# Paired key products, earlier norm vectors, and a new order of work in a decoder layer

### What is the reference?

```python
# B=4 batches of T=256 tokens, C=256 channels, 16 heads of D=16
xx = shift(x) - x                       # token before, minus this one
r, k, v = (x + xx*tm_r) @ Wr.T, (x + xx*tm_k) @ Wk.T, (x + xx*tm_v) @ Wv.T
g = sigmoid((x + xx*tm_g) @ Wg.T)
w = exp(-exp(time_decay))
for t in range(T):                      # per head, state S is 16 x 16
    kv = k_t[:, None] * v_t[None, :]
    o_t = r_t @ (S + u[:, None] * kv)   # u = time_first: the "bonus"
    S = w[:, None] * S + kv
x = layernorm(x + layernorm(o*g @ Wo.T) * ln_w + ln_b)
q, kk = ctx @ Wq.T + bq, ctx @ Wk.T + bk
x = layernorm(x + xm(x, softmax(q @ kk.T)))
gate, up = x @ dequant(gate_W).T, x @ dequant(up_W).T      # 2048 wide
out = layernorm(x + (gelu_tanh(gate) * up) @ dequant(down_W).T)
```

### What does the change do?

- VectorE multiplies the keys into both spread banks with one instruction of twice the size (32 instead of 64).
- The bonus product goes to GpSimd; ScalarE first copies the bank into SBUF. The token differences of batches 1 to 3 go to GpSimd.
- One bit operation in six is fused into the next (18 become 15).
- `wo`, `ln` and the first `xtok` are loaded ahead of the scales; the scale broadcasts are split by weight, and the value parts by quad, with other loads between.
- Two of the four transposed attention tiles live in the space of `ctxT`, so none is rewritten.
- Each engine has a new order. Ahead of the first `up` block stand 38 spreads, 14 projections, 9 sum groups and 2 output products on TensorE (before 18, 8, 4 and 1), and ahead of the last scale product that it needs stand 36 scans and 19 key products on VectorE (before 16 and 16; up to `x2lo` of batch 0, 16 and 17).

```diff
-BIT_OPS = 6
+BIT_OPS = [(0, 0), (0, 1), (0, 2), (1, 0), (1, 2)]
...
-ENGINE_OF = {"weight": ["vector"] * 24, "ilo": ["pool"] * 32}
+ENGINE_OF = {"weight": ["vector"] * 24, "ilo": ["pool"] * 32, "xx": ["vector", "pool", "pool", "pool"]}
...
+        "fin": [56, 100, 159, 199],
...
+        "kv": [19, 24, 29, 34, 38, 42, 47, 50, 54, 58, 63, 68, 73, 78, 83, 88, 92, 98, 104, 121, 125, 143, 148, 152,
+            155, 161, 167, 175, 179, 186, 190, 194],
...
+        "scan": [21, 22, 25, 27, 30, 32, 35, 36, 39, 40, 43, 45, 48, 49, 51, 52, 55, 57, 60, 61, 64, 65, 70, 71, 75,
+            76, 80, 81, 84, 85, 89, 90, 95, 96, 99, 102, 118, 119, 122, 123, 126, 127, 144, 145, 149, 150, 153, 154,
+            157, 158, 163, 164, 168, 170, 176, 178, 182, 183, 188, 189, 191, 192, 195, 197],
...
+        "weight": [31, 37, 46, 69, 77, 79, 93, 103, 106, 107, 108, 109, 111, 113, 114, 115, 129, 135, 136, 137, 138,
+            139, 140, 141],
...
+        "x2lo": [97, 160, 196, 216],
...
+        "gate": [77, 84, 88, 90, 94, 98, 101, 105, 129, 133, 136, 139, 143, 146, 150, 154, 173, 176, 179, 181, 183,
+            185, 187, 190, 202, 204, 206, 208, 210, 212, 214, 216],
...
+        "proj": [0, 1, 6, 7, 11, 14, 18, 29, 45, 46, 50, 53, 80, 82, 99, 104],
...
+        "spread": [4, 5, 8, 9, 12, 13, 16, 17, 19, 20, 23, 24, 26, 28, 30, 31, 34, 35, 39, 40, 43, 44, 47, 48, 51, 52,
+            55, 56, 59, 61, 64, 65, 66, 68, 71, 72, 76, 78, 86, 87, 91, 92, 95, 97, 107, 109, 113, 115, 119, 121, 126,
+            128, 132, 134, 140, 142, 147, 149, 155, 157, 161, 163, 166, 168],
...
+        "sum": [15, 25, 36, 37, 49, 54, 67, 74, 81, 103, 116, 123, 145, 151, 172, 175],
...
+        "up": [83, 85, 89, 93, 96, 100, 102, 106, 131, 135, 137, 141, 144, 148, 152, 156, 174, 177, 180, 182, 184, 186,
+            189, 192, 203, 205, 207, 209, 211, 213, 215, 217],
...
     "sync": {
-        "parts": [2],
-        "rows": [6],
-        "scales": [4],
-        "stack": [1, 7, 10, 12],
-        "store": [13, 14, 15, 16, 17],
-        "x": [0, 8],
-        "xtok": [3, 5, 9, 11],
+        "scratch": [0],
+        "split": [2, 7, 14],
+        "stack": [1, 3, 5, 6, 8, 10, 11, 13, 16, 17, 18, 19, 20, 21, 23, 24],
+        "store": [25, 26, 27, 28, 29],
+        "x": [4, 9],
+        "xtok": [12, 15, 22],
     },
...
-        attT = sb("attT", [P, 2, 2, 2, P])
+        attT01 = sb("attT", [P, 2, 2, 2, P])
+        attT23 = ctxT[:, :].rearrange("p (b k n q) -> p b k n q", b=2, k=2, n=2)
...
-                engine.wait_ge(loaded["split_down"], 16 * 8)
-            else:
-                engine.wait_ge(loaded["split"], 16 * 8)
+            engine.wait_ge(loaded[f"split{w}"], 16 * 8)
...
+        def shift_diff(engine, b):
+
+            xb = xT[:, b % 2]
+            engine.wait_ge(loaded[f"x{b}"], 16)
+            if b == 1:
+                engine.wait_ge(S["mix_ready"], 8)
+            else:
+                engine.wait_ge(S["mixs_ready"], 8 * (b - 1))
+            engine.tensor_tensor(xx[:, :, 1:T], xb[:, :, 0:T - 1], xb[:, :, 1:T], ALU.subtract).then_inc(S["xx_ready"], 1)
+            engine.tensor_tensor(xx[:, :, 0:1], xb[:, :, 1:2], xb[:, :, 0:1], ALU.subtract).then_inc(S["xx_ready"], 1)
...
-            def stack_v(b):
+            def stack_v(b, quad):
                 sp.wait_ge(S["vlo_ready"], b + 1)
                 if b >= 2:
                     sp.wait_ge(S["spread_done"], D * (b - 1))
-                for quad in range(QUADS):
-                    for m in range(3):
-                        sp.dma_start(vstack[32 * m:32 * m + 32, b % 2, quad, :],
-                                     vparts[32 * quad:32 * quad + 32, m, :]).then_inc(stacked[b][quad], 16)
+                for m in range(3):
+                    sp.dma_start(vstack[32 * m:32 * m + 32, b % 2, quad, :],
+                                 vparts[32 * quad:32 * quad + 32, m, :]).then_inc(stacked[b][quad], 16)
...
+            load(wo[:, :, :], w_chan[4].rearrange("(k p) n -> p k n", p=P), "wo")
+            load(ln[:, :, :], ln_vecs.partition_broadcast(P), "ln")
+            load_xtok(0)
             for kind, i in plan_of("sync"):
                 if kind == "stack":
-                    stack_v(i)
-                elif kind == "parts":
+                    stack_v(i // QUADS, i % QUADS)
+                elif kind == "scratch":
                     sp.wait_ge(S["parts_ready"], 6)
                     sp.dma_start(scratch.rearrange("w m k (j n) -> (k j) w m n", n=P), parts16).then_inc(S["scratch_ready"], 16)
+                elif kind == "split":
                     sp.wait_ge(S["scratch_ready"], 16)
+                    home = split_down if i == 2 else split[:, i]
                     for k in range(8):
-                        load(split[16 * k:16 * k + 16].rearrange("p w m n -> p (w m) n"),
-                             scratch[0:2].rearrange("w m k n -> k (w m) n")[k:k + 1].broadcast_to([16, 4, 2048]), "split")
-                elif kind == "rows":
-                    load(wo[:, :, :], w_chan[4].rearrange("(k p) n -> p k n", p=P), "wo")
-                    load(ln[:, :, :], ln_vecs.partition_broadcast(P), "ln")
-                elif kind == "scales":
-                    for k in range(8):
-                        load(split_down[16 * k:16 * k + 16],
-                             scratch[2].rearrange("m k n -> k m n")[k:k + 1].broadcast_to([16, 2, 2048]), "split_down")
+                        load(home[16 * k:16 * k + 16],
+                             scratch[i].rearrange("m k n -> k m n")[k:k + 1].broadcast_to([16, 2, 2048]), f"split{i}")
                 elif kind == "x":
                     load_x(i + 2)
                 elif kind == "xtok":
-                    load_xtok(i)
...
+                elif kind == "bonus":
+                    act.wait_ge(S["job_done"], job_no("bonus", i))
+                    act.activation(kur[:, :], job_ps[1], ACT.Copy).then_inc(bank_used[1], 1)
...
+                elif kind == "xx":
+                    shift_diff(pool, i)
...
+                elif kind == "bonus":
+                    taken(pool, "bonus", i)
+                    pool.wait_ge(S["vlo_ready"], i + 1)
+                    if i == 0:
+                        pool.wait_ge(S["spread_done"], FIRST)
+                    pool.tensor_tensor(unit(V, i), kur[:, :], unit(V, i), ALU.mult).then_inc(S["bonus_done"], 1)
...
                 elif kind == "kv":
-                    b = i // D
-                    dve.wait_ge(S["spread_done"], i + 1)
-                    if i % D == 0:
+                    b = KVS * i // D
+                    dve.wait_ge(S["spread_done"], KVS * i + KVS)
+                    if KVS * i % D == 0:
                         taken(dve, "proj", 4 * b + K)
-                    later = halves(kv_ps[i % KVS])[:, :, 1:T]
-                    dve.tensor_tensor(later, later, halves(unit(K, b))[:, :, 0:T - 1], ALU.mult).then_inc(S["kv_ready"], 1)
+                    later = ps[:, 0:KVS, :].rearrange("p s (h t) -> p s h t", h=2)[:, :, :, 1:T]
+                    keys = halves(unit(K, b)).unsqueeze(1)[:, :, :, 0:T - 1].broadcast_to([P, KVS, 2, T - 1])
+                    dve.tensor_tensor(later, later, keys, ALU.mult).then_inc(S["kv_ready"], 1)
                 elif kind == "scan":
-                    dve.wait_ge(S["kv_ready"], i + 1)
+                    dve.wait_ge(S["kv_ready"], i // KVS + 1)
                     if i == 0:
                         dve.wait_ge(S["decay_set"], 2)
                     if i >= RING:
                         dve.wait_ge(S["sum_done"], i - RING + 1)
                     dve.tensor_tensor_scan(state[:, i % RING, :], decays[:, :], kv_ps[i % KVS], 0.0, ALU.mult, ALU.add)\
                        .then_inc(S["state_ready"], 1)
-                elif kind == "bonus":
-                    dve.wait_ge(S["job_done"], job_no("bonus", i))
-                    dve.wait_ge(S["vlo_ready"], i + 1)
-                    if i == 0:
-                        dve.wait_ge(S["spread_done"], FIRST)
-                    dve.tensor_tensor(unit(V, i), job_ps[1], unit(V, i), ALU.mult).then_inc(bank_used[1], 1)
                 elif kind == "fin":
                     dve.wait_ge(S["sum_done"], D * (i + 1))
-                    taken(dve, "bonus", i)
+                    dve.wait_ge(S["bonus_done"], i + 1)
                     dve.tensor_tensor(unit(V, i), sum_ps, unit(V, i), ALU.add).then_inc(S["fin_done"], 1)
...
                 elif kind == "bits":
-                    w, at = divmod(i, BIT_OPS)
-                    e, op = divmod(at, 3)
+                    w, at = divmod(i, len(BIT_OPS))
+                    e, op = BIT_OPS[at]
                     src = p8[:, w, :].bitcast(U32)
                     mag, val = magnitude[:, :].bitcast(U32), code[:, e, :].bitcast(U32)
                     if at == 0:
                         dve.wait_ge(S["codes_ready"], w + 1)
                     if op == 0:
                         if i:
```

(125 more changed lines are left out.)

32 lines of the change are left out of this document (8 added, 24 removed), and 3 rows, old and new, of the table TIMES.

### Where does the old version spend its time?

How to read it: one execution, slowest core, us unless ns; L and a number is a source line. 1 busy time by engine, 2 the same in 40 slices (tenths; PEclk the granted TensorE clock), 3 DMA queues, 4 the chain that set the end, 5 groups by cost and what they waited for, 6 DMA issues and landing times.

```text
span 296.5 us, 4717 instructions
## 1 busy us (share of the span) xinstructions
PE 243.7 (82%) x1647; PEld 178.8 (60%) x1647; DVE 212.1 (72%) x346; ACT 170.1 (57%) x329; POOL 163.3 (55%) x140
## 2 busy tenths in 40 slices
PE   3947331766937899998799999999999999999992
PEld 2723100223724678754488777677768789888881
DVE  6896929795495899998978999899967561323302
ACT  3489250113486878656487574469567466458621
POOL 0318822495234198998686776995836833013510
PEclk9995575655897999999799999999999999999999
DMA  6996999300013000010001001100001000000011
GB/s 187 368 308 113 118 134 138 101 0 1 0 27 97 3 1 2 0 36 18 3 1 38 0 24 31 38 0 3 0 3 35 0 2 2 0 2 0 2 35 35
DMA packets 10886, 14.16 MB, mean 48 GB/s; under 512 B 2672, under 2 KB 9456, under 8 KB 10480
## 3 DMA queue, kind: packets, MB, share of 16 engines
q1 hardware_dynamic: 10864, 13.87, 20.1%
HBM read 11.05 MB, written 1.25 MB: 41 GB/s over the span
## 4 chain that ended last, share of the span: by engine, by line
PE 60%; DMA 9%; DVE 7%; POOL 7%; ACT 6%; SPq 6%; issue 4%; ACTq 0%; DVEq 0%; POOLq 0%
PE ps L721 25%; PE ps L849 14%; DMA ln<-ln_vecs 7%; PE ps L736 7%; POOL state L657 4%; PE ps L763 4%; SPq L396 3%; PE ps L822 3%; PE ps L753 2%; SPq L425 2%; PE ps L806 2%; DVE state L935 2%; PE ps L830 1%; DMA scale_parts<-junk 1%; DMA wproj<-w_chan 1%
## 5 line engine op out<-in xcount | busy, mean ns | idle before, releaser
L657 POOL TENSOR_TENSOR state<-state,proj 128x512 f32<-128x512 f32 x64 | 83.3, 1322 | 16.9 <-DVE state L935 16.1
L721 PE MATMUL ps<-late,w 128*128 128x256 f16 x768 | 88.7, 273 | 1.1 <-DVE late L1025 0.7
L721 PEld LDWEIGHTS ps<-late,w 128*128 128x128 f16 x768 | 74.3, 98 | 18.5 <-issue 6.2
L935 DVE TENSOR_TENSOR_SCAN state<-decays,ps 128x512 f32<-128x512 f32 x64 | 76.5, 1210 | 2.3 <-PE ps L763 1.8
L384 POOL TENSOR_TENSOR inter<-gelu,inter 128x512 f16<-128x512 f32 x32 | 37.3, 1171 | 41.0 <-ACT inter L641 40.8
L928 DVE TENSOR_TENSOR ps<-ps,proj 128x510 f32<-128x510 f32 x64 | 43.1, 685 | 5.4 <-PE ps L753 4.9
L849 PE MATMUL ps<-w,inter 128*128 128x256 f16 x384 | 45.2, 273 | 0.0
L849 PEld LDWEIGHTS ps<-w,inter 128*128 128x128 f16 x384 | 37.3, 98 | 8.3 <-issue 2.5
L736 PE MATMUL ps<-mix,wproj 128*128 128x256 f32 x128 | 34.3, 419 | 7.6 <-DMA wproj<-w_chan 5.0
L753 PE MATMUL ps<-vstack,spread_w 96*128 96x510 bf16 x60 | 24.4, 421 | 19.7 <-DVE state L935 19.6
L1071 DVE SCALAR_TENSOR_TENSOR gelu<-ps,gm,gelu 128x512 f32<-128x512 f32 x32 | 23.5, 740 | 20.5 <-ACT gelu L634 12.1
(11 more groups left out here) (116 smaller groups left out, 301.1 us busy)
## 6 DMA issues: line engine op xcount, KB each, us to landing
inter<-packed SPq DMA_DIRECT2D x2, 1024.0 KB, 8.9
w<-scale_parts SPq DMA_DIRECT2D x8, 256.0 KB, 10.5
vstack<-vparts SPq DMA_DIRECT2D x48, 32.0 KB, 1.9
wproj<-w_chan SPq DMA_DIRECT2D x4, 256.0 KB, 3.5
late<-packed SPq DMA_DIRECT2D x1, 1024.0 KB, 11.8
xtok<-x_tok SPq DMA_DIRECT2D x4, 256.0 KB, 10.3
split_down<-scale_parts SPq DMA_DIRECT2D x8, 128.0 KB, 19.6
xT<-x_chan SPq DMA_DIRECT2D x3, 256.0 KB, 10.1
```

The source lines that it names most:

```text
L657: pool.tensor_tensor(state[:, i % RING, :], state[:, i % RING, :], unit(R, b), ALU.mult)\
L721: mm = pe.matmul(bank[:, T * half:T * half + T], w16[:, w, k, a, n * P:n * P + P], x2T16[:, b % 2, x, k, :], start=(at == 0), stop=(at == 5))
L935: dve.tensor_tensor_scan(state[:, i % RING, :], decays[:, :], kv_ps[i % KVS], 0.0, ALU.mult, ALU.add)\
```

### How long did it take before?

| what | before |
|---|---|
| median of the runs | 297.57 us |
| profiled execution, its own time | 298.25 us |
| its span | 296.5 us |
| granted TensorE clock, mean | 0.906 |
| PE busy | 243.7 us (82%) |
| DVE busy | 212.1 us (72%), 346 instructions |
| ACT busy | 170.1 us (57%) |
| POOL busy | 163.3 us (55%), 140 instructions |

### What did the forecast say?

TensorE hardly rests from the first gate matmul to the last addition; before, GpSimd and VectorE idle behind scale broadcasts. Start 10 us later, dense stretch less 23 and 3 us of gaps: -16 us, so 282 us, range 273 to 293.

### What happened to the run time?

Faster: a run takes 3.8% less time than it did.

| | before | changed |
|---|---|---|
| median of the runs | 297.6 us | 289.6 us (286.2 to 292.7, 4 runs) |
| ratio, 95% interval | 1 | 0.962 (0.956 to 0.968) |
| the same kernel a second time, beside the experiments | 297.9 us | 291.1 us (287.0 to 293.0, 6 runs) |
| ratio of that, 95% interval | 1 | 0.972 (0.967 to 0.977) |
| profiled execution, own time (span) | 298.25 us (296.5) | 286.18 us (284.4) |

The ratios leave out executions over 1.5% above the fastest of their set (two of the four and two of the six), the medians do not, so the ratios read lower. The kernel is faster by 2 to 4%: 8.4 to 11.2 us by the ratios, 6.8 to 8.0 us between the medians.

The account below looks back on a forecast made before the run.

Parts of the forecast that it names:

- VectorE's wait for the scales: At VectorE's first weight product: it waits 6.07 us for scales, idle behind the scale broadcasts.
- The loads: Norm vectors, output weights and first token rows go ahead of the scales, so GpSimd's queue is not held; no separate size.
- The exchange: Work moves ahead of the first up block: dense TensorE stretch starts 10 us later, loses 23 and 3 us; net -16 us.
- The shortening: Out of TensorE's dense stretch: projections 10.4, spreads 4.3, sums 5, output product 1.7, small ones 2, gaps perhaps 3 us.
- VectorE's work ahead of the dense stretch: Before the first up block: +24 us of VectorE work against some 15 us of idle removed; start about 112 instead of 102.
- The 11 us of relief: On VectorE before the first up block: about 11 us less work from bits, differences, bonus and weights.
- GpSimd behind the scales: GpSimd idles behind the scale broadcasts: norm vectors land 21.52 us after issue, holding its queue before its state products.
- The bubble of the pairs: At VectorE's paired key products: both spreads must be done first, the second only after the second scan; 0.7 us if it occurs.
- the other side: Bubbles before most of 19 early pairs plus late weights: up block near 128 us, time 300 us; slower given 0.07.

### Why was the prediction right, and where it was off?

**The main cause.** The measured gain is 8.4 to 11.2 us of 297.7 (ratio 0.972 and 0.962 in two sets; 6.8 and 8.0 us between the medians). Its largest part is the three loads. With norm vectors, output weights and first token rows issued ahead of the scales, and nothing else changed, the kernel took 292.6 us, a ratio of 0.982 or 5.3 us less. The vectors landed at 23 instead of 55.5 us, and GpSimd's wait of 5.6 us for them was gone. TensorE's dense stretch, the time from the first up block to the last addition, began at 96.0 instead of 101.8 us: the first token addition ran 3.4 us sooner, and the projections behind it ran at a granted clock of 1.00 instead of 0.50 (2.4 instead of 1.2 GHz), so that one took 1.99 instead of 3.78 us. With all of the change except these loads the kernel took 299.7 us, no gain at all: GpSimd stood 16.4 us at its first token addition. The remaining 3.1 to 5.9 us come from the new order and VectorE's savings together; neither brought them alone. The order with the loads only took 295.8 us, 3.2 more than the loads alone. The savings in the old order with the loads (single keys) took 291.4 us (ratio 0.978), 1.2 us less than the loads alone with overlapping intervals: VectorE's wait for the scales grew from 7.6 to 9.8 us and took up most of what was saved.

The Trainium skill says (DMA: Bandwidth & Descriptors, Queues, rings and completion order) that an SDMA engine takes the descriptors of a ring in ring order. The trace agrees: the same 256 KB took 21.5 us to land behind the scale broadcasts and 11.5 us ahead of them. The larger part of the earlier landing is the earlier issue, at 11.5 instead of 33.9 us.

**The loads: named, but not priced.** The prediction had the early loads free GpSimd, but gave them no term of their own; all of its 16 us came from the exchange of dense stretch for a later start. In the new order the loads are what the exchange depends on: without them the ratio was 1.007.

**The exchange: right in kind, its terms in part by luck.** The prediction said that the dense stretch would begin later (112 instead of 102 us) and be 26 us shorter, net 16 us. It begins at 118.2 instead of 101.8 and is 160.3 instead of 188.9 us long: 28.6 us shorter, net 12.2 us in the profiled executions. The shortening was near by terms that offset each other, each a part of TensorE's time that left the stretch: spreads gave 7.1 us where 4.3 were put, output products 3.2 against 1.7, gaps 1.4 against 3; projections (11.4 against 10.4) and sums (5.1 against 5) were sized well. The forecast of 282 us, range 273 to 293, holds both medians, 289.6 and 291.1 us, but its middle was 8 and 9 us too low. Some 4 us of that are in the profiled execution (286.2 us) and are explained by the next step. The rest is the spread between executions of the same kernel, of which no cause was found.

**The step that failed: VectorE's work ahead of the dense stretch.** The prediction put it at 24 us more and took 15 us of idle time off, +10 us with rounding. Measured: 29.5 us more (104.5 against 74.9 us busy), 13.2 us of idle gone, +16.3 us. The scans (+23.2) and the pairs (23.2 against 11.5) were sized well. The 11 us of relief (bits, differences, bonus, weights) were not there: bits 3.6, differences 3.7 and bonus 1.4 us make 8.7, and against them stood a second final sum, one more maximum for the softmax, and instructions that ran longer, as the weight products (0.78 against 0.70 us each). What was left was 5.4 us. The net of that step was too small by 6 us; the shorter dense stretch gave 2.6 of it back.

**GpSimd behind the scales: right; VectorE's wait for the scales: not where the gain came from.** The prediction named both waits, 21.5 us from issue to landing of the norm vectors and 6.1 us of VectorE. With the loads alone the second grew to 7.6 us and the kernel still gained 5.3 us. In the changed kernel it is gone (the first weight product ran at 36.3 instead of 44.7 us), but what that alone is worth was not tried.

**The bubble of the pairs: small in this order.** A pair is one key product over both spread banks, and the bubble is VectorE's wait until both are filled. The prediction gave as the other side that bubbles, with late weight products, would push the start to 128 us. They cost 7.5 us of waits up to the start in the changed kernel; with single keys the waits fell to 2.8, but the start was 3.0 to 3.7 us later and the time 292.3 us. That is not all the pairs' doing: of 7.5 us more of busy time the key products were 1.9, and instructions that both kernels share ran longer. The danger was real elsewhere: with pairs in the old order the kernel took 323.3 us, with single keys in the same order 291.4. TensorE then waited 44.7 us for scans and VectorE 39.4 us for spreads. A pair takes both of two banks, so no bank is left to fill while the other is worked on. In the new order most pairs of spreads stand back to back and VectorE has other work between, and the wait stayed small; pairs with only the spreads moved in the old order were not tried.

A pair took 1.22 us against 2 x 0.685, as predicted. The Trainium skill (Perfetto Trace Analysis, Optimizing Scalar/DVE Operations) says that larger operations pay where the engine is saturated, and that breaking up instructions can help where an engine that is not saturated makes bubbles on others. The trace agrees with both: 0.15 us saved per pair where VectorE is full (busy for 104.5 of the first 118.2 us), 32 us lost in the old order (busy for 64% of the span).

**What stays open.** Two sets of the changed kernel differ by 1% in ratio. Its ten executions lie at two levels, 286.2 to 288.0 and 291.1 to 293.0 us, the lower with mean granted clocks of 0.945 to 0.957, the upper with 0.928 to 0.941. Whether the clock is cause or sign was not tried. Within the new order the offload of bonus and differences is the saving that is clear of noise: with it undone the kernel took 295.0 us (ratio 0.990, 5.3 to 8.2 us more). With single keys alone it took 292.3 us (0.981), and all four executions lie at the upper level of the changed kernel, so the pairs may be worth nothing or several us. With single keys, unfused bits and no offload it took 295.8 us (0.994); how these parts add up is not settled, nor what the split of the scale broadcasts adds.

### What carries over to other kernels?

Look for small loads that many later instructions need, standing in the queue behind large ones that few need yet; moving them was worth 5.3 of the 8.4 to 11.2 us here, and without it the rest of the change gained nothing. Work moved out of a stretch in which one engine is the limit is paid for in the stretch that it goes to: sum both, and count all instructions of the engine that is the limit there, not only those that the change is about. A saving ahead of a fixed wait, as that of VectorE ahead of the scales, can go into the wait. Before two steps that make up a double buffer are merged, look at the order of the engine that fills it.

### What did the runs show of the hardware?

From 34 to 56 us TensorE was busy for 9.1 of 22 us before, at a granted clock of 0.58, a mix of its levels of 2.4 and 1.2 GHz; in the changed kernel it was busy for 16.2 us there, at 0.84. Up to the dense stretch the clock was 0.75 before and 0.90 after. The stretch from 34 to 56 us was thus filled with more work, and more of it ran at the high level.

A load that lands sooner can give back clock as well as waiting: with the three loads moved and nothing else, the granted clock from 60 to 90 us rose from 0.72 to 0.89 (over the whole span from 0.897 to 0.904 in seven executions to 0.920 to 0.926 in four), and a projection of eight matmuls took 1.99 us at 1.00 where it had taken 3.78 at 0.50. From 62 to 70 us before, at 0.50, TensorE was busy for 4.0 of 8 us; from 58 to 66 us with the loads moved, at 0.79 and ahead of the rise to 1.00, for 5.5 of 8.

Some VectorE operations on SBUF took now and then over twice their usual time: 1.40 us (at 99.22 us) for the fused bit operation that took 0.68 (at 20.98 us) in the changed kernel. GpSimd was at work at both times, so that alone does not make the difference; the cause was not tried.
